# Slot rows of a four-layer graph network held and broadcast as bf16 instead of float32

### What does this kernel compute?

```python
x = _layernorm(x + _L0_gnn_ref(x, src, dst, edge_type_8, ...))   # h[src] through relation weights, summed at dst, twice
x = _layernorm(x + _L1_gnn_ref(x, src, dst, edge_attr_8, ...))   # pair = [p1[idx_i], p1[idx_j]]; p.at[idx_i].add(i2)
x = _layernorm(x + _L2_gnn_ref(x, edge_weight, src, dst, ...))   # three message layers:
#   ef = concatenate([nf[src], nf[dst], traj]); msg = leaky_relu(ef @ We.T + be)
#   red = segment_sum(msg, dst); h = leaky_relu(concatenate([nf, red]) @ Wn.T + bn)
x = _layernorm(x + _L3_gnn_ref(x, W, edge_weight, src, dst, edge_type_8))
```

### What does the change do?

`lrow` and `orow` are kept in device memory at half the width, as bf16 pairs seen as float32. The preparation rounds the numbers into bf16 (`lrow` by a new copy on the vector engine, `orow` in the copy that was there on the scalar engine). Each group's broadcast sends 128 x 1 KB instead of 128 x 2 KB into the first half of the same tile, and `mark` reads it as bf16; its output `ST` stays float32. The table `srow` is unchanged.

```diff
-        lrow = dram("lrow", T, P)
-        orow = dram("orow", T, P)
+        lrow = dram("lrow", T, P // 2)
+        orow = dram("orow", T, P // 2)
...
         rows = [sb(f"rows{s}", [P, W]) for s in range(2)]
+        slot_rows = [t.bitcast(BF16)[:, 0:W] for t in rows]
...
+        row4_16 = row4.bitcast(BF16)[:, 0:W]
+        lrow_16 = Wd[0].bitcast(BF16)[0:Q, 0:W]
...
-                            load("rows_in", now, rows[now.r % 2], row_of(lrow, now).partition_broadcast(P))
+                            load("rows_in", now, rows[now.r % 2][:, 0:W // 2], row_of(lrow, now).partition_broadcast(P))
...
-                        load("rows_in", g, rows[g.r % 2], row_of(orow, g).partition_broadcast(P))
+                        load("rows_in", g, rows[g.r % 2][:, 0:W // 2], row_of(orow, g).partition_broadcast(P))
...
+            link(vec.tensor_copy(lrow_16, Wd[1][0:Q, :]))
             dve.sem_inc(lrow_made, 1)
...
-                    sig(vec.tensor_scalar(ST[g.r % 2], rows[g.r % 2], iotaP[:, :], None, ALU.is_equal), "marked")
+                    sig(vec.tensor_scalar(ST[g.r % 2], slot_rows[g.r % 2], iotaP[:, :], None, ALU.is_equal), "marked")
...
-            sc.copy(row4, bank[0][0:Q, :]).then_inc(lrow_moved, 1)
+            sc.copy(row4_16, bank[0][0:Q, :]).then_inc(lrow_moved, 1)
```

More of the change, by code:

```diff
@@ L514, in _ @@
             sp.wait_ge(lrow_made, 1)
-            sp.dma_start(lrow.rearrange("(c i) q -> i c q", i=Q), Wd[1][0:Q, :].rearrange("p (c q) -> p c q", c=G)
+            sp.dma_start(lrow.rearrange("(c i) q -> i c q", i=Q), Wd[0][0:Q, 0:W // 2].rearrange("p (c q) -> p c q", c=G)
                          ).then_inc(small_out, 16)
@@ L519, in _ @@
             sp.wait_ge(lrow_moved, 1)
-            sp.dma_start(orow.rearrange("(c i) q -> i c q", i=Q), row4.rearrange("p (c q) -> p c q", c=G)
+            sp.dma_start(orow.rearrange("(c i) q -> i c q", i=Q), row4[:, 0:W // 2].rearrange("p (c q) -> p c q", c=G)
                          ).then_inc(small_out, 16)
```

### Where does the old version spend its time?

How to read it: one execution, slowest core, us unless ns; L and a number is a source line. 1 busy time by engine, 2 the same in 40 slices (tenths; PEclk the granted TensorE clock), 3 DMA queues, 4 the chain that set the end, 5 groups by cost and what they waited for, 6 DMA issues and landing times. The chain is left out here.

```text
span 7686.3 us, 130211 instructions
## 1 busy us (share of the span) xinstructions
PE 5778.2 (75%) x31932; PEld 3877.3 (50%) x31932; DVE 5067.3 (66%) x10628; ACT 2398.1 (31%) x5146; POOL 5031.2 (65%) x4778
## 2 busy tenths in 40 slices
PE   5676588677777788888868888778878887888544
PEld 1244355555555443443445555566657664555433
DVE  9855766666665576666669999645535456999444
ACT  0044311011111355555546666412212221222232
POOL 0477277677777588888877777465646555554577
PEclk8799866688888899999989999889979998999555
DMA  4055333355555465565556666489969986555343
GB/s 168 12 159 166 108 76 76 66 113 116 115 115 111 91 112 105 105 108 108 106 129 188 190 190 188 134 166 181 186 131 190 177 174 118 146 144 130 110 126 102
DMA packets 779445, 1006.46 MB, mean 131 GB/s; under 512 B 197714, under 2 KB 409026, under 8 KB 779038
## 3 DMA queue, kind: packets, MB, share of 16 engines
q1 hardware_dynamic: 576042, 828.70, 33.9%
q0 software_dynamic: 195936, 147.78, 22.2%
q10 hardware_dynamic: 7316, 28.33, 0.9%
HBM read 639.76 MB, written 364.49 MB: 131 GB/s over the span
## 5 line engine op out<-in xcount | busy, mean ns | idle before, releaser
L729 POOL DMA_INDIRECT Z<-A,csrcI x1960 | 1993.0, 1017 | 1009.0 <-issue 530.3
L763 POOL DMA_INDIRECT A<-sums,tgtI x392 | 641.9, 1638 | 146.3 <-issue 117.6
L713 POOL DMA_INDIRECT big<-pay,hI x392 | 390.5, 996 | 398.0 <-DVEq L940 268.2
L1975 PEld LDWEIGHTS bank<-ident,Z 128*128 128x128 f32 x3136 | 492.3, 224 | 241.2 <-issue 241.2
L1973 PE MATMUL bank<-cin,wna 128*128 128x512 f32 x588 | 359.4, 696 | 288.2 <-DMA cin<-x2Ts 108.0
L729 POOL DMA_INDIRECT aux<-XC,srcI x392 | 390.5, 996 | 244.2 <-issue 108.2
L1610 ACT COPY sums<-bank 128x256 f32<-128x256 f32 x686 | 252.7, 368 | 791.5 <-DMA out_x<-sums,dstI 294.5
L1975 PE MATMUL bank<-ident,Z 128*128 128x128 f32 x3136 | 485.1, 306 | 0.0
L1099 DVE TENSOR_TENSOR aux<-wide,coef 128x512 f32<-128x512 f32 x392 | 252.2, 685 | 347.9 <-PE wide L1953 347.0
L729 POOL DMA_INDIRECT Z<-A,UI x392 | 398.8, 1017 | 119.5 <-issue 119.5
L782 POOL DMA_INDIRECT out_x<-sums,dstI x391 | 390.3, 998 | 132.3 <-issue 118.9
(11 more groups left out here) (410 smaller groups left out, 14433.8 us busy)
## 6 DMA issues: line engine op xcount, KB each, us to landing
rows<-lrow SPq DMA_DIRECT2D x392, 256.0 KB
A<-sums SPq DMA_DIRECT2D x588, 128.0 KB
Z<-A SPq DMA_DIRECT2D x588, 128.0 KB
Z<-A,csrcI POOLq DMA_INDIRECT x1960
XC<-big SPq DMA_DIRECT2D x97, 260.0 KB, 2.0
A<-coef ACTq DMA_DIRECT2D x1, 25088.0 KB
X1s<-hout SPq DMA_DIRECT2D x98, 256.0 KB
rows<-srow SPq DMA_DIRECT2D x98, 256.0 KB
```

What stands on the lines that cost most here:

```text
L713: pool.indirect_dma_start(out=pg[:, t, :, :].rearrange("p e f -> p (e f)"), out_offset=None, in_=pay[:, :], in_offset=bass.IndirectOffsetO ...
L729: pool.indirect_dma_start(out=dst(k), out_offset=None, in_=table, in_offset=bass.IndirectOffsetOnAxis(ap=index[:, n * G + k:n * G + k + 1] ...
L763: pool.indirect_dma_start(out=A3[:, :], out_offset=bass.IndirectOffsetOnAxis(ap=tgtI[:, m * G + k:m * G + k + 1], axis=0), in_=sums[m % 4] ...
L1975: ins = te.matmul(col(ps, k), col(Z[g.r].rearrange("p h k d -> p (h k d)"), k), ident[:, :], start=False, stop=k == G - 1)
```

### How fast was the old version?

| | us |
|---|---|
| time, median of 3 runs | 7695.99 |
| lowest and highest of them | 7690.0 and 7701.59 |
| the profiled execution | 7688.06 |
| its span in the profile | 7686.3 |

### Faster or slower?

New time over old: 0.9938, so faster.

The changed kernel takes 7652.67 us (median of 6 runs, 7635.41 to 7663.36) against 7695.68 us (6 runs, 7688.08 to 7701.59) for the kernel before: ratio 0.9938, 95% interval 0.9928 to 0.9949, 43 us less. The profiled execution took 7657.29 us. Measured again later, with the same two kernels, the ratio was 0.9954 (0.9937 to 0.997).

A forecast was written before the change was run, and what follows sets the result against it. The prediction took DMA to bound the two later message passes and summed 7696 - 65 (those passes) - 8 (other passes) to about 7623 us, 8 times in 10 between 7560 and 7685, with chance 0.84 for faster.

The forecast's parts named there:

- Which passes gain: The two later message passes, DMA shares 0.92 and 0.85, are limited by DMA; the other passes by the vector engine or gpsimd.
- A floor near 5 us per group: In the later message passes, gpsimd's four gathers, 4 x 0.96 us plus gaps, set a minimum that is not reached.
- That the rows lie on the path: In the later message passes, rows are issued ahead of the next `cin` on the same queue, so freed time counts.
- The size of the gain per group: In the later message passes, 3.2 x 128/1,047 = 0.39 us freed per group; 0.33 us x 196 groups = 65 us taken.
- The other passes: The first two passes that send rows and the last one gain 5 to 10 us from lighter traffic.
- Rounding in the preparation: Rounding the numbers in the preparation costs under 1 us.
- The mark on bf16: Comparing bf16 instead of float32 leaves the mark at 0.49 us, its output staying float32 and its column count the same.
- The rival that the forecast named: Mark slows to about 0.69 us over 294 groups, half-size packets cost as much as before: 7755 us; slower had chance 0.04.

### Why was the prediction right in its mechanism and too high in its size?

The main cause: the kernel became 43 us faster because the two later message passes (M1) are limited by what their DMA traffic takes, and each of their 196 groups moves 128 KB less on the direct queue. These two passes became 45 us shorter (693.0 and 694.9 us to 669.5 and 673.2), and 45.6 us in a second pair of traces. With float32 rows put back in these two passes alone the kernel took as long as before the change (ratio 1.0003). The granted TensorE clock has no part in it: it was 0.89 and 0.88 in the two passes before and after. Whether the limit is the DMA engines themselves or the device memory behind them, the runs can't tell.

The two M1 passes in full, each with the fix behind it, from the traces: us per group, the time itself and the time of each queue's packets spread over the 16 DMA engines. Each row is one execution. Rows marked "faster chip" are from a chip on which the kernel before took 7651.75 us, where another took 7700.39 us.

| kernel | time | direct queue q1 | gathers' queue q0 |
|---|---|---|---|
| before | 7.08 | 3.22 | 2.82 |
| after | 6.85 | 2.79 | 2.97 |
| before, again | 7.07 | 3.24 | 2.83 |
| after, again | 6.83 | 2.79 | 2.96 |
| before, new addresses | 6.99 | 3.22 | 2.89 |
| after, old addresses | 6.82 | 2.78 | 3.06 |
| float32 rows in M1 (faster chip) | 6.87 | 3.19 | 2.71 |
| four row buffers (faster chip) | 6.65 | 2.77 | 2.90 |
| 16 of 512 numbers (faster chip) | 6.48 | 2.38 | 3.03 |
| half of the kept store (faster chip) | 6.44 | 2.47 | 2.90 |

- **Which passes gain.** The forecast said that only the two later message passes, with DMA shares of 0.92 and 0.85, are held by DMA. This was right, and the time follows the bytes whatever they are: sending 16 of the 512 numbers there brought 41 us more, halving the store of another tile there 38 us more, each for about 128 KB per group. A floor near 5 us per group, which the forecast derived from gpsimd's four gathers, was not reached: with 16 numbers sent, 271 gathers, four per group, were issued in 400 us, so a group took 5.9 us.
- **That the rows lie on the path.** Right. The reason given was their place in the queue ahead of the next `cin`. It was not tested by itself, since all that a group moves on this queue stands ahead of the next `cin`, the halved store too. What the runs exclude is that the wait for the mark on this queue holds the passes: with four row buffers in place of two the queue's wait for the mark (181 of 400 us) was gone, and the ratio to the kernel before was 0.995, as with the change alone. So the bytes of the queue count, and not when it may issue them.
- **The size of the gain per group: this step missed.** The forecast took the direct queue's time in proportion to bytes, 0.39 us per group freed, and counted 0.33 us x 196 = 65 us of it, without a source for the part left off. Measured were 45 us, 0.23 us per group. By the table the direct queue freed 0.43 us, more than forecast, and the gathers' queue took 0.15 us more for the same bytes; 0.05 us more is unused. 0.43 - 0.15 - 0.05 leaves the 0.23 us. The second pair says the same (0.45 freed, 0.13 taken back, 0.23 gained). The stretch that the forecast had read shows it too. From 5100 to 5500 us the packets of the direct queue took 49.0% of the engines' time for 64.92 MB, at 1.049 MB a group 61.9 groups, so 3.17 us per group; after the change 43.2% for 59.36 MB, at 0.918 MB a group 64.7 groups, so 2.67 us. That is 0.50 us freed. But the gathers' queue went from 43.6% to 48.0%, 2.82 to 2.97 us per group, and 0.07 us more is unused. The group's time in this stretch falls by 0.50 - 0.15 - 0.07 = 0.28 us (6.46 to 6.18 us). The gathers' share rose in the second pair of traces too, from 42.6 to 47.6%. The forecast held the gathers' cost constant while the rest of the traffic changed.
- **Why the gathers' packets take longer** was not isolated. On one chip they took 2.71 us per group with float32 rows put back and, with less to move on the direct queue, 2.90 with bf16 rows in four buffers, 3.03 with 16 numbers sent, 2.90 with half of a store left out. How large the rise is, one trace doesn't tell exactly: it was about 0.2 us between the two kernels with the old addresses of the tables, and 0.07 us between the two with the new. The Trainium skill's page "DMA: Bandwidth & Descriptors", section "Issuing engines are not separate DMA queues", says that transfers started by any engine run on the same 16 DMA engines and interleave. The shares here are in keeping with it: the two queues together fill 93% of 16 engines before and 91% after.
- **The other passes.** The forecast gave them 8 us. The last pass gained 2 us in both pairs of traces; the first two that send rows (P and M0) came out 6 us longer in one pair and 12 us shorter in the other, so no gain of theirs is shown. Rounding in the preparation was put at under 1 us; the two copies that round take 0.43 and 0.59 us, of which only the first is new.
- **The mark on bf16.** The forecast left it at 0.49 us, and it took 487 ns before and after. The rival that the forecast named had two parts. A loss of rate to 0.69 us by mixed types did not come. Nor did packets of half the size cost as much as whole ones: on the direct queue in M1 a 1 KB packet took 46 ns and a 2 KB packet 84 ns (medians), before and after. The Trainium skill's page "VectorE: DVE Perf Modes", section "What auto-detection actually checks", ties one of the fast modes to a single source and a destination in SBUF (the engines' on-chip memory) whose outermost dimensions longer than one are both even or equal, not to 16-bit types, and the 16-bit modes to every tensor being 16-bit. The trace agrees: float32 output from bf16 input took 487 ns as from float32, while an operation with two float32 sources of this shape took 685 ns.
- **Addresses** of tables in device memory, which the change also moves, are not the cause: the float32 kernel with the new addresses had a ratio of 1.0005 (0.9993 to 1.0017), the change with the old ones 0.9949 beside 0.9954 with the new. In the one trace of the float32 kernel with the new addresses the M1 passes were 15.6 us shorter than in the kernel before; its time over ten executions shows no such gain, and why that trace differs stays open.

### What carries over to other kernels?

Find the passes in which DMA is the limit and count what a change takes out of them per group; here the same saving in the other passes that send the rows brought 2 us in the last one and nothing that stands out of the spread in the first two. When direct traffic and gathers share the DMA engines, don't count all of the engine time freed in one queue as gained. Here about half arrived: 0.43 us was freed in a group and 0.23 us gained. Before reading a pass time of one trace against another, make sure that both come from the same chip, and let the median of several executions decide: even on one chip these two passes differed by 15.6 us in two kernels whose times agree.

### What did the runs show of the hardware that was not expected?

The kernel before took 7651.75 us on one chip and 7700.39 us on another (13 executions each), a difference as large as the whole effect of the change; with float32 rows in M1 on the faster chip, these two passes took 1346.5 us against 1384.9 us for the kernel before on the slower one. The DMA share did not show how much there was to gain: on the faster chip it was 0.93 (5100 to 5500 us) with float32 rows in M1 and still 0.90 with 16 numbers sent, while the two passes fell from 1346.5 to 1270.0 us.
